# Feed-forward part as one stream of column slices, with the experts ahead of the fourth shared group

## What was changed

The feed-forward part becomes a stream of blocks: three shared groups, eight experts, the fourth shared group. A block is nine units: the low-rank slice, then eight slices of 128 hidden columns. In the stream the up products of a unit are issued, then the down products of the unit three before it, which are added into all four (or five) output tiles at once. The hidden values live in a ring of five slices in place of a whole array. The mixing steps of the fourth group are placed at fixed units of the first three blocks (`LATE`), with the routing at unit 26, and the scatter follows there. Weights are staged and split in quarters, on separate staging buffers for w1 and w2, while the block before still runs; the shared weights are loaded and split twice, for blocks 0 to 2 and for block 11. Their first w1 load and split lie inside the last group of attention. The last expert's results are scattered and loaded back while the fourth shared group runs.

```diff
+        BLOCKS = [("shared", g) for g in range(NG - 1)] + [("expert", e) for e in range(E)] + [("shared", NG - 1)]
+        LATE = dict(ms=2, sum1=2, stats1=4, x1=4, key0=6, key1=6, top=6, diff=7, keep_arg=8, exp_args=9, keep_arg_d=10,
+                    exp_args_d=10, new_terms=11, num=12, den=13, den_kept=14, num_kept=15, num_new=16, quot1=17, quot2=18,
+                    quot3=19, mix0=21, mix1=21, x2=22, x2T0=24, x2T1=24, logits=25, choice=26, places=27)
+        if LATE["places"] >= FIRST * UNITS:
+            LATE["choice"], LATE["places"] = FIRST * UNITS - 1, FIRST * UNITS - 1
...
         @block.gpsimd
-            mix_steps("x2", "places")
-            shared_rests(3)
-            wait_apart(pool, s["rows_done"], ONE + NG, waits)
-            for b in range(GB):
-                for k in range(K):
-                    scatter(b, k)
+            for n in range(NB * UNITS):
+                at, u = divmod(n, UNITS)
+                if u and not is_expert(at):
+                    hidden_rest(n)
+                if n % 2 and n < 2 * QUARTERS:
+                    rest_w2(0, n // 2)
...
+                rests_of_weights(at, u)
+                if u == 3 and at and is_expert(at - 1):
+                    send(BLOCKS[at - 1][1])
+                for step in late_steps(n):
+                    mixing(NG - 1, step, late=True)
+                sent = n - LATE["places"] - 1
+                if LATE["places"] == FIRST * UNITS - 1:
+                    if sent == -1:
+                        wait_apart(pool, s["rows_done"], ONE + NG, waits)
+                        for b in range(GB):
+                            for k in range(K):
+                                scatter(b, k)
...
+            def hid_products(n, j):
+                f = n % UNITS - 1
+                for i, k in ((0, 0), (0, 1), (1, 0)):
+                    m = nc.tensor.matmul(accs[j], hid[n % RING][i][:, j * P:(j + 1) * P], w2_p[k][:, f * C:(f + 1) * C], start=False,
+                                         stop=(f == FC - 1 and i == 1), skip_group_check=True)
...
+            up(0)
+            pe.wait_ge(s["proj1_free"], ONE + 3 * NP * NG)
+            up(1)
+            up(2)
             outs(NG * NP - 1, 1, True)
...
+            for n in range(LAG, NB * UNITS + LAG):
+                at, u = divmod(n, UNITS)
+                if n == FIRST * UNITS:
+
+                    pe.wait_ge(s["rows_done"], ONE + NG)
+                    turn_slots(0, 0)
+                    turn_slots(0, 1)
+                    down(downs)
+                    turn_slots(0, 2)
+                    down(downs + 1)
+                    down(downs + 2)
+                    downs += LAG
+                if n < NB * UNITS:
+                    up(n)
+                if downs == n - LAG:
+                    down(downs)
+                    downs += 1
+                if is_expert(at + 1) and at + 1 > FIRST and u in (2, 4, 6):
+                    turn_slots(BLOCKS[at + 1][1], u // 2 - 1)
+                for step in late_steps(n):
+                    mixing(NG - 1, step, late=True)
```

More of the change, by code:

```diff
@@ L46 @@
 FC = HID // P
+QUARTERS = 4
+QUARTER = CC * HID // QUARTERS
+UNITS = FC + 1
+LAG = 3
+RING = LAG + 2
 CAP = int(NTOK * 1.25 / E)
@@ L184, in decoder_layer @@
         slot_at = sb("slot_at", [P, GB, K], U32)
-        weight, target_f = sb("weight", [P, ST]), sb("target_f", [P, ST])
-        target = sb("target", [P, ST], U32)
+        weights_, targets_f = ([sb(f"{n}{i}", [P, ST]) for i in range(2)] for n in ("weight", "target_f"))
+        targets = [sb(f"target{i}", [P, ST], U32) for i in range(2)]
         rms, rms_var = sb("rms", [P, GB]), sb("rms_var", [P, GB])
@@ L208, in decoder_layer @@
[L208 to L211, removed]
+            sq_sum = sb("sq_sum", [P, GT])
         with ExitStack() as scope:
             sb = sbuf_in(scope)
-            stage = sb("stage", [P, CC * HID])
-            x2_stage = [sb(f"x2_stage{i}", [P, CC, GT]) for i in range(2)]
@@ L227, in decoder_layer @@
-            wu_whole, wu_odd, wu_sb = sb("wu_whole", [STACK, C]), sb("wu_odd", [STACK, C]), sb("wu_sb", [STACK, C], F32R)
-            rows_in = sb("rows_in", [P, ST, ROW])
[L229 to L234, removed]
+            feed = [[sb(f"feed0{i}", [P, CC, SLOTS], F32R) for i in range(2)]]
@@ new lines, in decoder_layer, with hidden @@
+            w2_stage = sb("w2_stage", [P, FC * C])
+            w2_p = [sb(f"w2_p{i}", [P, FC * C], F32R) for i in range(2)]
+            hid, full = [None] * RING, []
+            def hidden(n):
+                hid[n] = [sb(f"hid{n}{i}", [P, SLOTS], F32R) for i in range(2)]
+            hidden(1)
+            hidden(2)
+            full += [sb(f"full{i}", [P, GT]) for i in range(3)]
+            for n in (3, 4, 0):
+                hidden(n)
+            full.append(sb("full3", [P, GT]))
+            feed.append([sb(f"feed1{i}", [P, CC, SLOTS], F32R) for i in range(2)])
@@ L264, in decoder_layer @@
         TURNS = 3
-        SHARED_UPS = (FC + 1) * NG
-        def turned_slots(n, part):
+        BLOCKS = [("shared", g) for g in range(NG - 1)] + [("expert", e) for e in range(E)] + [("shared", NG - 1)]
+        NB = len(BLOCKS)
+        LAST_UNIT = NB * UNITS - 1
+        FIRST = BLOCKS.index(("expert", 0))
+        SHARED_OF = [i for i in range(NB) if BLOCKS[i][0] == "shared"]
+        SETS = [sum(BLOCKS[i][0] == "expert" or BLOCKS[i - 1][0] == "expert" for i in range(1, at + 1)) for at in range(NB)]
@@ new lines, in decoder_layer, with is_expert, columns, ntiles @@
+        NSETS = SETS[-1] + 1
+        def is_expert(at):
+            return at < NB and BLOCKS[at][0] == "expert"
+        def columns(at):
+            return [slice(0, CAP), slice(CAP, SLOTS)] if is_expert(at) else [slice(0, GT)]
+        def ntiles(at):
+            return ST if is_expert(at) else GB
+        def next_set(at):
+            return SETS[at + 1] if at + 1 < NB and SETS[at + 1] != SETS[at] else None
+        def new_set(at):
+            return SETS[at] if at and SETS[at] != SETS[at - 1] else None
@@ new lines, in decoder_layer, with late_steps, turn_bank, turned_slots @@
+        assert set(LATE) == set(STEPS)
+        if LATE["places"] >= FIRST * UNITS:
+            LATE["choice"], LATE["places"] = FIRST * UNITS - 1, FIRST * UNITS - 1
+        def late_steps(n):
+            return [AT[name] for name in STEPS if LATE[name] == n]
+        val_bank = val_ps[:].rearrange("p b c -> p (b c)")
+        def turn_bank(c, late):
+            return val_bank if late and c else turn_ps[:]
+        def turned_slots(e, n, part):
+            at = BLOCKS.index(("expert", e))
+            to = feed[at % 2][part][:]
@@ L456, in _ @@
-            with sp.Fori(0, E - 1) as e:
-                expert(e, False)
-            expert(E - 1, True)
+            sp.wait_ge(s["val_done"], ONE + 2 * NP * NG)
+            for h in range(2):
+                load_w2(0, h)
+            def load_rows(e):
+                if e:
+                    sp.wait_ge(s["meta_done"], e)
+                    sp.wait_ge(s["slots_turned"], TURNS * e)
+                else:
+                    sp.wait_ge(s["scattered"], FILLED + SENT * NG)
+                sp.dma_start(rows_in[:], slot_rows.rearrange("(e j p) c -> e p j c", p=P, j=ST)[e]).then_inc(s["rows_ld"], 16)
@@ new lines, in _ @@
+            load_wd(1)
+            load_wu(1)
+            load_b1(1)
+            for h in range(2):
+                load_w1(1, h)
+            for h in range(2):
+                load_w2(1, h)
+            load_x2(2)
+            load_rows(0)
+            for e in range(E):
+                w = SETS[BLOCKS.index(("expert", e))] + 1
+                if w < NSETS:
+                    load_wd(w)
+                    load_wu(w)
+                    load_w1(w, 0)
+                if e + 1 < E:
+                    load_rows(e + 1)
+                if w < NSETS:
+                    load_b1(w)
+                    load_w2(w, 0)
+                    load_w1(w, 1)
+                    load_w2(w, 1)
@@ L573, in mixing, with rest, rest_w1, rest_wd @@
                     scatter(*divmod(n, K))
-            def pair(g, hp, mixing, split=(), split_out=False):
+            def rest(n, lead, parts_, whole, done):
+                wait_apart(pool, s[lead], n, waits)
+                g_.tensor_tensor(out=parts_[1], in0=whole, in1=parts_[0].bitcast(F32), op=ALU.subtract).then_inc(s[done], 1)
+            def rest_w1(w, q):
+                rest(QUARTERS * w + q + 1, "w1_lead", [quarter(t, q) for t in w1_p], quarter(w_stage, q), "w1_split")
+            def rest_wd(w):
+                rest(w + 1, "wd_lead", [t[:, :, 0:LOW] for t in wd_p], wd_stage[:], "wd_split")
+            def rest_w2(w, q):
+                rest(QUARTERS * w + q + 1, "w2_lead", [quarter(t, q) for t in w2_p], quarter(w2_stage, q), "w2_split")
+            def pair(g, hp, mixing, split=(), split_out=False, ahead=False):
                 piece_n = NPIECE * (g * NP + hp + 1) + 2
```

(236 more changed lines are left out.)

583 lines of the change are left out of this document (238 added, 345 removed).

## The program it belongs to

```python
# x, ctx: (16, 128, 256) f32; 2048 tokens, C = 256
# 1 lightning attention, 16 heads of 128, blocks with decay; RMS over 2048 channels, sigmoid gate, w_out; then x + attention, layer norm -> x1
# 2 wkv scan: k = x1, v = ctx, along the 128 tokens of a sequence; x1 + scan, layer norm -> x2
# 3 mixture of experts on x2, then x2 + moe, layer norm
probs = softmax(x2 @ gate_w); top_p, top_i = top_k(probs, 2)
for k in range(2):                       # each expert takes at most cap = 320 tokens per k
    buf = rows of x2 placed by (expert, position)
    h = gelu(buf @ w1 + b1)              # 256 -> 1024, E = 8 experts
    y = h @ w2 + b2 + gelu(buf @ wd) @ wu    # 1024 -> 256, rank 32
    out += y[of the token] * top_p[:, k]
sh = gelu(x2 @ sw1 + sb1) @ sw2 + sb2 + gelu(x2 @ swd) @ swu
out += 0.2 * sh
```

## The kernel as it stood

| | |
|---|---|
| time, median of 3 (range) | 1081.69 us (1078.17 to 1081.82) |
| the profiled execution's own time | 1078.46 us |
| its span | 1076.7 us |
| PE busy | 968.8 us (90%) |
| DVE / POOL / ACT busy | 674.8 / 508.7 / 461.7 us |
| granted TensorE clock, mean | 0.965 |
| HBM read / written | 111.81 / 43.66 MB |

### One profiled run, no edit

How to read it: one execution, slowest core, us unless ns; L and a number is a source line. 1 busy time by engine, 2 the same in 40 slices (tenths; PEclk the granted TensorE clock), 3 DMA queues, 4 the chain that set the end, 5 groups by cost and what they waited for, 6 DMA issues and landing times.

```text
span 1076.7 us, 19313 instructions
## 1 busy us (share of the span) xinstructions
PE 968.8 (90%) x6524; PEld 894.2 (83%) x6528; DVE 674.8 (63%) x1147; ACT 461.7 (43%) x853; POOL 508.7 (47%) x383
## 2 busy tenths in 40 slices
PE   6899999999999999999999869689899999999960
PEld 5799998888998888989889858578799999999960
DVE  4755556788657788556896567742455755466526
ACT  3545443343333432333423264155355644566413
POOL 6766653453324654135643357544543355343515
PEclk9999999999999999999999978899899999999995
DMA  7565766665454553464635425000332332323115
GB/s 249 202 231 207 252 221 202 227 205 168 124 182 156 157 177 117 142 206 128 187 122 163 151 106 196 1 1 14 136 99 82 116 116 85 123 71 131 60 49 202
DMA packets 85211, 155.21 MB, mean 144 GB/s; under 512 B 8831, under 2 KB 38819, under 8 KB 82851
## 3 DMA queue, kind: packets, MB, share of 16 engines
q1 hardware_dynamic: 79138, 136.48, 39.1%
q0 software_dynamic: 6016, 17.98, 4.8%
HBM read 111.81 MB, written 43.66 MB: 144 GB/s over the span
## 4 chain that ended last, share of the span: by engine, by line
PE 67%; DVE 15%; issue 8%; ACT 5%; DMA 4%; POOL 1%; SPq 0%; DVEq 0%; ACTq 0%; POOLq 0%
PE proj_ps L705 19%; PE y_ps L904 15%; PE val_ps L717 8%; PE y_ps L752 7%; PE mixed_ps L739 5%; PE score_ps L729 4%; PE proj_ps L889 4%; DMA rows_in<-slot_rows 2%; PE turn_ps L766 2%; DVE hid_p L1592 2%; ACT hid_p L1124 1%; DVE gated L1243 1%; PE score_ps L889 1%; PE mixed_ps L889 1%; DVE den L1314 1%
## 5 line engine op out<-in xcount | busy, mean ns | idle before, releaser
L705 PE MATMUL proj_ps<-x_all,w_both 128*128 128x512 f32 x1152 | 294.9, 400 | 10.6 <-DVE x_all L1428 7.9
L705 PEld LDWEIGHTS proj_ps<-x_all,w_both 128*128 128x128 f32 x1152 | 208.4, 190 | 48.8 <-DVE x_all L1428 7.9
L583 POOL TENSOR_TENSOR sq_sum<-sq_sum,square 128x512 f32<-128x512 f32 x64 | 82.7, 1292 | 263.5 <-ACT square L1004 263.2
L904 PE MATMUL y_ps<-w_p,hid_p 128*128 128x256 f32 x1344 | 174.5, 289 | 11.4 <-issue 8.6
L904 PEld LDWEIGHTS y_ps<-w_p,hid_p 128*128 128x128 f32 x1344 | 170.1, 197 | 12.4 <-issue 10.0
L621 POOL TENSOR_TENSOR w_p<-stage,w_p 128x2048 fp32r<-128x2048 f32 x16 | 74.1, 4631 | 115.9 <-ACT w_p L1138 108.8
L998 ACT ACTIVATE tanh_qk<-proj_ps 128x512 f32<-128x512 f32 x128 | 76.0, 597 | 106.5 <-PE proj_ps L705 106.5
L1592 DVE TENSOR_TENSOR hid_p<-full,hid_p 128x320 fp32r<-128x320 f32 x128 | 98.5, 802 | 21.1 <-ACT hid_p L1124 21.1
L752 PE MATMUL y_ps<-wo_both,gated 128*128 128x256 f32 (+1 forms) x768 | 106.6, 288 | 4.8 <-POOL gated L586 4.8
L1124 ACT ACTIVATE full<-proj_ps,b_sb 128x320 f32<-128x320 f32 (+1 forms) x80 | 47.9, 599 | 138.5 <-PE proj_ps L889 114.1
L889 PE MATMUL proj_ps<-feed,w_p 128*128 128x320 f32 (+1 forms) x480 | 89.6, 337 | 19.4 <-ACT hid_p L1124 11.8
(11 more groups left out here) (207 smaller groups left out, 1554.3 us busy)
## 6 DMA issues: line engine op xcount, KB each, us to landing
w_both<-w_parts SPq DMA_DIRECT2D x72, 512.0 KB, 4.5
stage<-in_w SPq DMA_DIRECT2D x16, 1024.0 KB, 5.0
w_parts<-w_both SPq DMA_DIRECT2D x24, 512.0 KB, 4.5
w_both<-w_parts SPq DMA_DIRECT2D x48, 256.0 KB, 3.2
wo_both<-wo_parts SPq DMA_DIRECT2D x24, 512.0 KB, 5.4
w_stage<-in_wp SPq DMA_DIRECT2D x24, 256.0 KB, 4.5
slot_rows<-init_row POOLq DMA_DIRECT2D x8, 650.0 KB, 4.8
rows_in<-slot_rows SPq DMA_DIRECT2D x8, 650.0 KB, 4.1
```

The lines of the kernel that those rows point to most:

```text
L583: g_.tensor_tensor(out=sq_sum[:], in0=sq_sum[:], in1=square[r][:], op=ALU.add).then_inc(s["sq_added"], 1)
L705: m = nc.tensor.matmul(proj_ps[bank][:], w_slot[i][:, a:a + HD], x_all[k][:, c, g * GT:(g + 1) * GT], start=(n == 0), stop=(n == len(produ ...
L904: nc.tensor.matmul(to, hid[i][:, f, t], w2_p[k][:, f * C:(f + 1) * C], start=(f == i == k == 0), stop=False)
```

## On the chip

The edit saved 1.7% of the run time.

The changed kernel takes 1061.65 us (median of four runs, 1059.94 to 1063.11) against 1079.93 us before: a ratio of 0.983, 95% interval 0.980 to 0.986. The profiled execution took 1063.11 us, with a span of 1061.4 us.

The account below looks back on a forecast made before the run. It took the mixing chain to bound the stretch after attention and TensorE the experts: first expert near 730 us, experts to 997, fourth group to 1022, tail to a 1048.5 us span, about 1052 us measured, range 1036 to 1070.

Parts of the forecast that it names:

- the middle: From the last attention product to the first expert's ups: 619.6 to 769.2 us before, first expert forecast near 730 us.
- The fourth group leaves the stretch behind attention: After attention: 27 units take 73 us, less than the mixing chain; scatter follows routing, first expert starts near 730 us.
- The mixing chain, not the products, sets the date of the routing: After attention: the mixing chain outlasts the 73 us of shared units; routing ready at about 710 us, against 736.9 before.
- Attention ends at 619.6 us as before: End of attention: the forecast counted from the kernel before, whose last attention product ends at 619.6 us.
- Scatter, load, turning and split take 20 us: Between routing and first expert: scatter at once, 20 us with TensorE mostly idle, from about 710 to near 730 us.
- Experts need 33.4 us each, 267 us: Expert part: most gaps at phase changes go, 33.4 us each against 34.1 before, 267 us in all, to 997 us.
- The fourth group comes back with 24.4 us: Behind the experts: 9 x 1.38 us of ups and 4 x 2.99 us of downs, 24.4 us, to 1022 us.
- The second load and split of the shared weights lies beside TensorE's work: Reloading shared weights for the fourth shared group: it runs beside TensorE's work.
- The tail is 26.5 us: Kernel's end: last scatter and load hidden by the fourth group, leaving 25.5 us and about 1 us of evacuation.
- The strongest way to the other side: Mixing chain tied to every unit keeps first expert at 769 us; about 1098 us; chance of slower 0.04.

## Afterwards

### Why the prediction was right, and which of its terms missed

The time was forecast as 1052 us, within 1036 to 1070 us; it is 1061.65 us, against 1079.93 us before. The direction and the mechanism of the middle were right, and the gain was 18 us where 28 were forecast.

**The main cause of the measured outcome is the stream of slices, not the new order.** With four shared groups ahead of the experts as in the old kernel, but in the stream, the kernel took 1053.63 us where the kernel before took 1081.07 us on the same chip: the stream, with the early weight loads and the splits in quarters that belong to it, is worth 27 us, and putting the fourth group behind the experts gives 8 of them back (5.7 us of it in the traces behind attention, the rest ahead of it, where profiles of the same code differ). In the spans the 25.1 us of the stream are 25.0 us less between attention and the first expert and 10.1 us less in the experts and their last products, against 6.3 us of later attention and 3.7 us of longer tail. The forecast gave no sum for either part alone. Its terms, sorted so, have the stream as the gain (a routing 27 us earlier, experts 6 us shorter) and the move as a small loss (12 us less from the routing to the first expert, 24.4 us back, 8 us less of tail: 4 us lost, where the traces have 5.7). So it had the cause on the right side without naming it.

- *The fourth group leaves the stretch behind attention, the scatter follows the routing at once, and the first expert starts about 110 us after attention.* It started 115 us after it. The group's place in that stretch was cheaper than the 12 us of the forecast's dates: with the group left there, in the stream, the first expert started after 124.6 us, so the group costs the stretch 9 us, since most of it runs in the 20.4 us for which TensorE otherwise waits for the scattered rows. Behind the experts the same group stands alone and costs 26 us, and hides 11 us of tail.
- *The mixing chain, not the products, sets the date of the routing, and it is ready about 90 us after attention.* It took 91.7 us, 93.6 us in the stream with the old order, and 117.4 us before. This term was right. Its date, 710 us, was not: routing ended at 721.7 us because attention ended 10.4 us later.
- *Attention ends at 619.6 us as before.* This was put in without a reason, and it is the step that missed by most: it ended at 630.0 us. Of the 10.4 us, 6.9 us had gathered by the RMS products of the first group (172.4 us against 165.5). Not seen in the diff were the fills of three buffers, 1.7 us of DVE, which now stand at the kernel's start ahead of a copy that TensorE waits for. With the fills moved away the kernel took 1058.59 us, and attention ended 6.4 us earlier in the profiled execution, 2 us of it by the fills, an estimate, and the rest with the clock granted there. Three up products of 1.38 us were moved ahead of the last attention product; they add only 1.9 us, since TensorE had waited 2.1 us for GpSimd at that place. The cause of the remaining 2 us is open.
- *Scatter, load, turning and split take 20 us.* They took 23.8 us (721.7 to 745.4), since 36 down matmuls of the third group, 4.3 us at the full clock, are issued between the turning of the rows and the first up.
- *Experts need 33.4 us each, 267 us.* They took 258.2 us, and that with a 7.1 us wait for the second expert's rows that was not foreseen. Without it, and with the three units of downs (5.4 us) that run in the next block, that is 32.1 us each, against 34.1 before. The forecast took 0.7 us of gaps out of each expert, and 2.0 us went: in each stretch of 40 us from 760 to 1000 us TensorE was busy for 40.00 us, against 34.5 to 38.3 before. The 7.1 us is a late request: with the copies that release the load put a unit earlier, the kernel took 1055.79 us.
- *The fourth group comes back with 24.4 us.* It came back with 30.7 us, as the down products that the last expert owes at that point had been left out: 3 x 1.8 us. Of the other 0.9 us, 0.4 us is a wait for the rests on GpSimd.
- *The second load and split of the shared weights lies beside TensorE's work.* Right: without it the kernel took 1062.16 us.
- *The tail is 26.5 us.* It was 27.1 us.

Added up, the end of attention (+10.4 us), the routing (+1.3), the way to the first expert (+3.7), the experts (-8.8), the fourth group (+5.7, against the 25 us between the forecast's dates) and the tail (+0.6) make the 12.9 us by which the span of 1061.4 us lies above the forecast span of 1048.5 us. That the time stayed well inside the range is in part luck: the experts gained 8.8 us more than forecast, and this hid most of the late attention. The step from span to time was short as well. The median of before lies 5.0 us above its span, so a span of 1048.5 us goes with 1053.5 us and not with 1052.

The strongest way to the other side, a mixing chain tied to every unit and kept as long as before, did not happen: the chain became 24 us shorter in the stream. Two of the traces show where. Before, DVE stood for 8.0 us waiting to split a whole weight array, and the first layer norm's output was written behind that, 27.5 us after attention; in the stream with the old order it was written after 16.3 us. The scan up to its output (`mix`) then took 8 us longer in the stream. From there to the routing the stream is 20 us shorter: `mix` had waited 11 us for TensorE before it was turned, and the products for the routing's positions 5.7 us. Timeline before:

```profile
638.68 2.29 DVE L1519 TENSOR_TENSOR w_p<-stage,w_p 128x2048 fp32r<-128x2048 f32 x1 [8.00 <-ACT w_p L1138]
...
643.61 3.54 DVE L1259 TENSOR_SCALAR x<-pre,moments,rstd 128x256 f32<-128x256 f32 x4
...
687.96 2.60 POOL L567 TENSOR_TENSOR mix<-mix,keep_e 128x1024 f32<-128x1024 f32 x1 [2.72 <-DVE keep_e L1328]
...
701.62 0.60 PE L766 MATMUL turn_ps<-ident,mix 128*128 128x128 f32 x4
...
728.62 0.20 DVE L1369 CAST onehot_b<-onehot 128x64 bf16<-128x64 f32 x1
...
734.57 0.18 PE L818 MATMUL turn_ps<-onehot_b,prefix_b 128*128 128x16 bf16 x1
```

and in the stream with the old order:

```profile
637.99 4.22 DVE L1368 TENSOR_SCALAR x<-pre,moments,rstd 128x256 f32<-128x256 f32 x4 [1.23 <-POOL rstd L636]
...
691.04 2.36 POOL L667 TENSOR_TENSOR mix<-mix,keep_e 128x1024 f32<-128x1024 f32 x1 [4.78 <-DVE keep_e L1437]
...
693.54 1.09 PE L897 MATMUL turn_ps<-ident,mix 128*128 128x128 f32 x4
...
716.69 0.20 DVE L1478 CAST onehot_b<-onehot 128x64 bf16<-128x64 f32 x1
...
716.95 0.18 PE L951 MATMUL turn_ps<-onehot_b,prefix_b 128*128 128x16 bf16 x1 [0.34 <-DVE onehot_b L1478]
```

What stood ahead in both waits on TensorE were whole down tiles of 24 products; in the first case they had started only when a run of eight hidden rests on GpSimd (16.5 us) was over. In the stream both steps come at once. This is read from the traces; no run changed one of these places alone.

### What to carry to other kernels

When a block of work is moved, ask what its old place would be without it: work that runs inside a wait for something else costs its old place little (9 us here) and its new place its full length (26 us). The stream, which interleaves two phases with a lag of a few units and splits weights in quarters, was worth more than the order of the blocks. Some 10 us of it are TensorE's gaps at the edges of phases; the larger 25 us come from a chain on other engines that no longer stands behind whole arrays and whole tiles, and were not tried apart. The stream has its own price where the stream ends, as all tiles finish together: the last expert's five scatters then stand behind the last product, 3.8 us that tile by tile had hidden.

### What the runs showed of the hardware

TensorE's granted clock near the kernel's start was not the same in three profiles with the same code there, each behind the same wait of 3.7 us: the changed kernel, the one with the order put back and the one with the earlier request. They reached the end of attention at 626.4, 628.1 and 630.6 us, with a granted clock between 40 and 60 us of 1.00, 0.91 and 0.83, a mean over its two levels of 2.4 and 1.2 GHz. A clock 0.09 lower for 20 us is worth at most 1.8 us, an estimate from these rows, and the second is 1.7 us later than the first. Each kernel was profiled once, so it stays open whether it is the execution or the kernel that decides. The Trainium skill, in "TensorE: Matmul & The Clock Gate", Part 1, says that how many matmuls run at the lower clock at the start varies between runs of one kernel. The three granted clocks fit that, but as they are of three kernels they do not test it.

GpSimd and DVE slow each other. The rest of 128x512 elements on GpSimd took 1.25 to 1.3 us alone and up to 2.36 us while DVE ran operations on two tensors; and at the end of the changed kernel the sum of 128x1024 elements on DVE took 3.04 us beside a like sum on GpSimd, and 1.24 us in the kernel with the order put back, where GpSimd was not in its way. In the timeline of the changed kernel:

```profile
1034.63 2.34 POOL L806 TENSOR_TENSOR den<-num,den 128x1024 f32<-128x1024 f32 x1 [3.58 <-DMA den<-expert_out]
1035.02 3.04 DVE L1737 TENSOR_TENSOR ctx_sb<-step_w,ctx_sb 128x1024 f32<-128x1024 f32 x1
1038.09 1.23 DVE L1741 TENSOR_TENSOR ctx_sb<-ctx_sb,y_all 128x1024 f32<-128x1024 f32 x1
```

The Trainium skill, in "GPSIMD Engine Reference", Specifications, says that GpSimd's interfaces to SBUF are shared with VectorE, and that VectorE instructions in a two-port mode or with two SBUF inputs contend for them; the 3.04 us against 1.23 us, of sums with two SBUF inputs, agree with that.
